# Last expert products of a vision tower in two PSUM banks, one query sum on VectorE, and a later load of token weights

## The chip, the cores and the metric

One Trainium2 chip runs the kernel on 8 cores at once. Each core computes 8 of the 64 images and talks to no other. The metric is the device time in microseconds (us) of the slowest core, as the median of several runs. TensorE (PE) multiplies, VectorE (DVE), ScalarE (ACT) and GpSimd (POOL) work on rows and tiles, SyncE (SP) issues most of the DMAs.

## The reference, cut to what matters

```python
h = _L0_tok_ref(x, ...)                      # 4 Fourier layers, 32 channels, 12 x 12 modes, then relu and 1 channel
h = h + _L0_attn_ref(_layernorm(h), ...)     # rotary q and k, decay mask, no softmax
h = h + _L0_ffn_ref(_layernorm(h), ...)      # 8 experts of 64 -> 128 -> 64, gelu, two largest gates
h = h + _L1_attn_ref(_layernorm(h), ...)     # relu scores, causal mask
h = h + _L1_ffn_ref(_layernorm(h), ...)      # below
...
out = tokens
for e in range(E):                           # E = 8, D = 64
    h = jax.nn.gelu(tokens @ w1[e] + b1[e], approximate=False)
    y = h @ w2[e] + b2[e]
    out = out + combine[:, e:e + 1] * y      # combine: 0 but for the two chosen experts of a token
```

An image is 64 tokens of 64 numbers here, so a core has 512 tokens: 4 tiles of 128 tokens, or 2 streams of 2 tiles.

## The kernel before, in words

The program is written by hand: one instruction list for each engine, in one block, ordered by counting semaphores. Nothing reorders it. A loop over the four Fourier layers (`for l in range(L)`) comes first. Then come attention, gate and experts, twice (`attention(n)`, `gate(n)`, `experts(n)`, n = 0 and 1).

In every layer TensorE mixes the modes into PSUM (`mix`, L752), turns the products to channels (`to_channels`, L767, which counts the semaphore `y_ps`) and goes on to the inverse and forward transforms (L781 to L891). The mode weights of a layer are loaded by SP while the layer before runs. Behind the third layer SP also loads the token weights: `split_x` (500 KB), `split_h` (512 KB, the second matrices of the experts) and `split_b` (4 KB, their biases), all counted by one semaphore `ld_split`. GpSimd waits for all three, then splits them into high and low f16 parts (L572 to L578), and after that folds the head's sums (L515 to L527), which VectorE takes up at L1336.

In the first attention the queries and keys are rotated: two products on VectorE (L1432) and a sum, of which VectorE makes the keys' half (L1435, `k_t`) and GpSimd the queries' half (L616, `q_t`), for stream 0 and then stream 1. TensorE multiplies them to scores (L1014) of stream 0, then fills with `keep_warm` (L637, products of zeros that nobody reads), then scores of stream 1. VectorE masks the scores (L1444) and TensorE forms the context (L1023).

Experts of n = 0 are eight products of 64 columns for each of 4 tiles. Experts of n = 1 are four products of 128 columns, each a pair of experts side by side. For each k TensorE writes the hidden values (`hidden(k)`, L1047 and L1048, two products of 512 columns), ScalarE applies gelu (L1200), and TensorE multiplies by the second matrix: a bias product over the whole bank (L1063) and then the tiles (L1068 in fp32; L1075 in f16 parts for some k of n = 0). The hidden values of k + 3 are made ahead of product k. VectorE multiplies the bank by the token's gate (`weight`, L1514) and adds the result to `tok` (`add`, L1526; `add_half`, L1560). In n = 1 GpSimd adds the two experts of the pairs k = 0 and 1 (L628), VectorE adds both halves of pairs 2 and 3 one by one. Twelve fills stand between experts 0 and attention 1 (`WARM_ADD`), and one ahead of the products of every `experts` (`WARM_EXPERTS`). At the end SP stores `tok`.

`s_block_diagonal`, `mode_weights` and `mode_products` in the rows are large buffers of the layers that the token part uses again for small tiles. `banks_a` to `banks_d` are the four pairs of PSUM banks: in the token part `T0, T1` are the halves of `banks_c`, `U0, U1` of `banks_d`, `G0, G1` of `banks_a` and `Q0, Q1` of `banks_b`.

Of the kernel before, what the change touches and what calls it, by code (L numbers as in the profile page):

```python
# [14 lines left out]
KYG, J4 = 3, 4  # L15
# [4 lines left out]
COLS = B * S  # L20
# [15 lines left out]
WARM_HEAD, WARM_ADD, WARM_ROPE, WARM_SCORES = 4, 12, 5, 2  # L36
# [241 lines left out]
def build_program(nc, d, out):  # L278
    f32 = mybir.dt.float32
    ALU, ACT, X_AXIS = mybir.AluOpType, mybir.ActivationFunctionType, mybir.AxisListType.X  # L280
    with ExitStack() as ctx:
# [44 lines left out]
        def turned(l, g):  # L326
# [15 lines left out]
        ld_token, ld_split, ld_last = sem("token_constants_loaded"), sem("token_weights_loaded"), sem("last_layer_loaded")  # L342
        ld_modes = [[sem(f"mode_weights{i}_{g}_loaded") for g in range(KYG)] for i in range(2)]
# [22 lines left out]
                                             "gate_step", "shifted", "tanh", "hid", "high", "low", "y", "prod", "pair", "sum", "memset", "inv")}  # L366
# [37 lines left out]
        def experts_of(n):  # L404

            return (E, D, 0) if n == 0 else (E // 2, 2 * D, E)

        with nc.Block() as block:
            @block.sync
            def _(sp):  # L410
# [23 lines left out]
                for l in range(L - 1):  # L434
                    for g in range(KYG):
                        for half in range(2):
                            behind_unit(l, 2 * g + half)
                            load_modes(l + 1, g, half)
                    behind_unit(l, OG - 2)
                    if l == 0:  # L440
                        for h in range(2):
                            for m in range(MID):
                                at = 64 * h + Y16 * m
                                sp.dma_start(t.acc[at:at + Y16].rearrange("p h n -> p (h n)"), d["x_head"][Y16 * h:Y16 * h + Y16]).then_inc(ld_img, 16)
                    elif l == 1:
                        sp.dma_start(t.pack["token"][:], d["token"]).then_inc(ld_token, 16)
                        behind_unit(l, OG - 1)
                        sp.dma_start(t.pack["last"][:], d["last"]).then_inc(ld_last, 16)
                    else:
                        for n in SPLITS:  # L450
                            sp.dma_start(t.split[n], d[n]).then_inc(ld_split, 16)


                sp.wait_ge(ts["sum"], SUMS + 6)
# [4 lines left out]
            def _(pool):  # L459
# [166 lines left out]
                for k in range(2):  # L626
                    pool.wait_ge(ts["prod"], E + k + 1)
                    P.tensor_tensor(t.prod[k][:, :, 0:D], t.prod[k][:, :, 0:D], t.prod[k][:, :, D:2 * D], ALU.add).then_inc(ts["pair"], 1)  # L628

            @block.tensor  # L630
            def _(pe):
# [358 lines left out]
                def attention(n):  # L990
# [18 lines left out]
                    for s in range(STREAMS):  # L1009
                        pe.wait_ge(ts["q"], STREAMS * n + s + 1)  # L1010
# [29 lines left out]
                def experts(n):  # L1040
# [12 lines left out]
                    pe.wait_ge(ts["lgc"], n + 1)  # L1053
                    keep_warm(WARM_EXPERTS, Q0)
                    for k in range(H):
# [5 lines left out]

                        o = Y_BANKS[k % Y_RING][:, 0:TILES * W].rearrange("p (t w) -> p t w", t=TILES)
# [26 lines left out]
            def _(act):  # L1089
# [118 lines left out]
                for n in range(2):  # L1208
# [11 lines left out]
                    experts(n)  # L1220

            @block.vector
            def _(dve):
# [201 lines left out]
                def attention(n):  # L1425
                    layernorm(2 * n)
                    for s in range(STREAMS):
                        part = slice(SC * s, SC * s + SC)
                        if n == 0:
# [5 lines left out]
                            V.tensor_tensor(t.k_t[:, part], t.rope_a[64:128, part], t.rope_b[64:128, part], ALU.add).then_inc(ts["k"], 1)  # L1435
                        else:
# [111 lines left out]
                weight(0, 7)  # L1548
# [25 lines left out]
                dve.wait_ge(ts["prod"], last)  # L1574
                for i in range(2):
                    add_half(3, i)
# [119 lines left out]
```

## Time and profile before

| what | us |
| --- | --- |
| median of 3 runs | 216.54 (216.17 to 216.75) |
| profiled execution, its own time | 217.33 |
| span of its slowest core, core 1 | 215.6 |
| spans of the eight cores | 213.1 to 215.6 |

The profiled execution is one run with the hardware profiler. Its own time is 1.7 us more than the span, from the first to the last instruction, and 0.79 us above the median of the runs. Mean granted TensorE clock of core 1 is 0.992 of full speed. All rows below are of core 1, and times in them count from the start of its span.

### The profile page before, as it was taken

What the parts mean: (1) busy time and instruction counts of PE and PEld (TensorE: products, weight loads), DVE (VectorE), ACT (ScalarE), POOL (GpSimd) and SP (SyncE); (2) the same over time, 40 slices, a digit from 0 to 9 for tenths busy, and PEclk for the clock granted to TensorE, in tenths of its full rate; (3) what the DMA queues carried; (4) which work ended last, traced back from release to release, by engine and by line L of the source; (5) the groups of instructions that cost most, each with busy time, mean ns of one, the idle gap of its engine ahead of it and who ended that gap; (6) DMA issues with size and microseconds to landing.
All of it is one profiled execution on the core that took longest, in us unless ns stands there. A gap on an engine that the chain in (4) does not pass through costs nothing.

```text
span 215.6 us, 8754 instructions; the slowest of 8 cores (213.1 to 215.6 us)
## 1 busy us (share of the span) xinstructions
PE 202.0 (94%) x3887; PEld 138.0 (64%) x3887; DVE 153.9 (71%) x369; ACT 122.9 (57%) x251; POOL 100.9 (47%) x109
## 2 busy tenths in 40 slices
PE   8969999999999999999989999899999998999991
PEld 3659855667885566778655686775444564776480
DVE  7374749973767997377599756676985777896775
ACT  2263649873755897275598835656854712913140
POOL 9800092460493147018044680799994332553320
PEclk9996999999999999999999999999999999999999
DMA  4980005750000467000037760000000000000001
GB/s 94 279 260 8 3 0 162 224 159 5 6 3 3 146 156 245 19 6 3 3 70 219 187 169 5 3 3 3 3 3 0 0 3 0 0 5 0 0 3 24
DMA packets 5289, 13.39 MB, mean 62 GB/s; under 512 B 1189, under 2 KB 1762, under 8 KB 5252
## 3 DMA queue, kind: packets, MB, share of 16 engines
q1 hardware_dynamic: 5166, 12.74, 20.7%
q8 instruction: 31, 0.51, 1.0%
q10 hardware_dynamic: 86, 0.09, 0.4%
q14 instruction: 6, 0.05, 0.1%
HBM read 12.70 MB, written 0.13 MB: 60 GB/s over the span
## 4 chain that ended last, share of the span: by engine, by line
PE 74%; DVE 8%; ACT 6%; DMA 5%; issue 3%; POOL 1%; SPq 1%; DVEq 0%
DMA mode_weights<-in_w_modes 5%; PE banks_a L827 4%; ACT r_h L1148 4%; PE banks_d L827 4%; PE banks_b L827 4%; PE banks_c L827 3%; PE banks_a L866 3%; PE banks_b L885 3%; PE banks_b L637 3%; PE banks_b L752 2%; PE banks_c L752 2%; PE banks_b L866 2%; PE banks_c L866 2%; PE banks_d L752 2%; DVE r_l L1310 2%
## 5 line engine op out<-in xcount | busy, mean ns | idle before, releaser
L507 POOL CAST gs_h<-mode_products 128x384 f16<-128x384 f32 x15 | 7.5, 503 | 26.4 <-ACT mode_products L1154 26.4
L1124 ACT ACTIVATE s_block_diagonal<-s_spectrum 32x384 f32<-32x384 f32 x24 | 12.6, 523 | 9.2 <-DVE s_spectrum L1255 5.7
L487 POOL TENSOR_TENSOR q_full<-pack_rest,q_w_spread 128x1024 f32<-128x1024 f32 x3 | 5.8, 1928 | 25.6 <-ACT q_w_spread L1139 15.8
L509 POOL TENSOR_TENSOR gs_l<-mode_products,gs_h 128x384 f16<-128x384 f32 x15 | 15.0, 1001 | 1.2
L637 PE MATMUL banks_b<-zeros 128*128 128x512 f16 x59 | 15.0, 381 | 0.0
L587 POOL TENSOR_TENSOR s_block_diagonal<-s_block_diagonal,minus_half 128x2 f32<-128x2 f32 x8 | 5.5, 693 | 17.1 <-DVE s_block_diagonal L1380 17.1
L1186 ACT ACTIVATE s_block_diagonal<-banks_c 64x256 f16<-64x256 f32 x8 | 2.9, 376 | 17.2 <-PE banks_c L986 17.1
L1310 DVE SCALAR_TENSOR_TENSOR r_l<-banks_a,r_h 128x512 f16<-128x512 f32 x16 | 10.3, 683 | 2.7 <-ACT r_h L1148 2.6
L1310 DVE SCALAR_TENSOR_TENSOR r_l<-banks_d,r_h 128x512 f16<-128x512 f32 x16 | 10.3, 683 | 2.1 <-ACT r_h L1148 2.0
L1310 DVE SCALAR_TENSOR_TENSOR r_l<-banks_b,r_h 128x512 f16<-128x512 f32 x16 | 10.3, 683 | 1.5 <-ACT r_h L1148 1.3
L1310 DVE SCALAR_TENSOR_TENSOR r_l<-banks_c,r_h 128x512 f16<-128x512 f32 x16 | 10.3, 683 | 1.5 <-ACT r_h L1148 1.3
L1148 ACT ACTIVATE r_h<-banks_a 128x512 f16<-128x512 f32 x16 | 8.7, 595 | 3.7 <-PE banks_a L827 3.7
L1148 ACT ACTIVATE r_h<-banks_d 128x512 f16<-128x512 f32 x16 | 8.7, 604 | 3.3 <-PE banks_d L827 3.3
L1148 ACT ACTIVATE r_h<-banks_c 128x512 f16<-128x512 f32 x16 | 8.7, 604 | 1.8 <-PE banks_c L827 1.8
L1148 ACT ACTIVATE r_h<-banks_b 128x512 f16<-128x512 f32 x16 | 8.7, 604 | 1.8 <-PE banks_b L827 1.8
L827 PE MATMUL banks_b<-t_h,pack_half 32*128 32x512 f16 x64 | 9.4, 377 | 0.0
L827 PE MATMUL banks_c<-t_h,pack_half 32*128 32x512 f16 x64 | 9.4, 377 | 0.0
L1258 DVE COPY s_block_diagonal<-s_spectrum 32x384 f32<-32x384 f32 x24 | 8.7, 361 | 0.8
L637 PE MATMUL banks_d<-zeros 128*128 128x512 f16 x22 | 7.8, 452 | 0.9 <-DVE zeros L1225 0.9
L637 PEld LDWEIGHTS banks_b<-zeros 128*128 128x128 f16 x59 | 5.7, 103 | 4.6
L515 POOL TENSOR_TENSOR head_sums<-head_sums,d_spectrum 128x512 f32<-128x512 f32 x4 | 5.0, 1266 | 7.0 <-ACT d_spectrum L1144 7.0
L1200 ACT ACTIVATE mode_weights<-banks_c,pack_token 128x512 f32<-128x512 f32 x9 | 6.1, 690 | 2.5 <-PE banks_c L1048 2.5
(430 smaller groups left out, 730.5 us busy)
## 6 DMA issues: line engine op xcount, KB each, us to landing
mode_weights<-in_w_modes SPq DMA_DIRECT2D x18, 384.0 KB, 3.9
mode_weights<-in_w_modes SPq DMA_DIRECT2D x3, 768.0 KB, 10.0
head_acc<-in_x_head SPq DMA_DIRECT2D x8, 64.0 KB, 2.2
mode_weights<-in_split_h SPq DMA_DIRECT2D x1, 512.0 KB
mode_weights<-in_split_x SPq DMA_DIRECT2D x1, 500.0 KB
pack_token<-in_token SPq DMA_DIRECT2D x1, 362.0 KB, 3.2
pack_half<-in_half SPq DMA_DIRECT2D x1, 312.0 KB, 4.1
pack_last<-in_last SPq DMA_DIRECT2D x1, 256.0 KB, 3.7
```

Source lines behind the costliest of these rows:

```text
L507: P.tensor_copy(y_spectrum(t, 0, n), t.g_full[n]).then_inc(gp_high, 1)
L509: P.tensor_tensor(y_spectrum(t, 1, n), t.g_full[n], y_spectrum(t, 0, n), ALU.subtract).then_inc(gp_low, 1)
L637: mm(bank, t.zeros[:].broadcast_to((128, 128)), t.zeros[:].broadcast_to((128, COLS)), start=True, stop=True)
L752: last = mm(o[:, :, j], t.s_bd[:, g, j, 2 * x3 + p], t.modes[l % 2][:, g, j, 2 * x3 + p], start=True, stop=True)
L827: last = mm(u_banks(l, n)[i], w, t.t1[a][own, n // 2 % 2, k], start=(step == 0), stop=(step == 5))
L866: last = mm(q_banks(l)[y][64 * i:64 * i + 64], t.q[b][own, l % 2, 2 * n + i].rearrange("p m y -> p (m y)"), t.r[a][own, n, i], start=(n == ...
L885: last = mm(QB[r][64 * j:64 * j + 64], t.q_last[b][own, 2 * p + i].rearrange("p m y -> p (m y)"), t.r[a][own, 2 * p + j, i], start=(p + i ...
L1124: A(placed(t, g, k), spread(t, g, k), cp).then_inc(bd_act, 1)
L1148: A(t.r[0][:, n, h], u_banks(l, n)[h], ACT.Relu).then_inc(r_high, 1)
L1200: last = A(t.hid[:, k % HID], HID_BANKS[k % RING], ACT.Gelu, bias=bias)
L1258: V.tensor_copy(placed(t, g, k), spread(t, g, k)).then_inc(bd_dve, 1)
L1310: V.scalar_tensor_tensor(t.r[1][:, n, h], u_banks(l, n)[h], 0.0, t.r[0][:, n, h], ALU.max, ALU.subtract).then_inc(r_low, 1)
```

## The change

It has four parts.

1. **Loads.** SP issues `split_x` where it did, under a semaphore of its own. `split_h` and `split_b` are issued only once `to_channels` of the fourth layer is done. GpSimd waits for them only ahead of the second matrices.
2. **Queries.** VectorE makes the query sum of stream 1 behind the key sum of stream 1, and GpSimd keeps that of stream 0 alone. The fills between the scores go from two to one.
3. **Last expert of n = 0.** Product k = 7 is made in two banks, tiles 0 and 1 in `Q1`, tiles 2 and 3 in `T0`. ScalarE weights the first (two activations of 128x64), VectorE the second.
4. **Experts of n = 1.** Product k = 0 comes ahead of `hidden(3)`, and the fill is gone. Products 1 to 3 are each made in two banks, with a bias product for each. ScalarE weights the left halves (four activations of 128x64 each), VectorE the right. Both halves of pair 0 are added by VectorE, GpSimd adds up pairs 1 and 2, VectorE pair 3.

```diff
-WARM_HEAD, WARM_ADD, WARM_ROPE, WARM_SCORES = 4, 12, 5, 2
+WARM_HEAD, WARM_ADD, WARM_ROPE, WARM_SCORES = 4, 12, 5, 1
...
+        def last_banks(k):
+            return (Y_BANKS[k], (None, T1, U0, Q0)[k])
...
-                        for n in SPLITS:
+                        sp.dma_start(t.split["split_x"], d["split_x"]).then_inc(ld_split_x, 16)
+                        sp.wait_ge(y_ps, L * KYG)
+                        for n in ("split_h", "split_b"):
                             sp.dma_start(t.split[n], d[n]).then_inc(ld_split, 16)
...
-                pool.wait_ge(ld_split, 48)
+                pool.wait_ge(ld_split_x, 16)
                 step(P.tensor_copy(t.w64_h[0:64], c["w64"]))
                 step(P.tensor_copy(t.w64_h[64:128], c["w64"]))
                 step(P.tensor_tensor(t.w64_l[0:64], c["w64"], t.w64_h[0:64], ALU.subtract))
+                pool.wait_ge(ld_split, 32)
...
-                for s in range(STREAMS):
-                    pool.wait_ge(ts["rope"], 2 * (s + 1))
-                    P.tensor_tensor(t.q_t[:, SC * s:SC * s + SC], t.rope_a[0:64, SC * s:SC * s + SC], t.rope_b[0:64, SC * s:SC * s + SC], ALU.add).then_inc(ts["q"], 1)
+                pool.wait_ge(ts["rope"], 2)
+                P.tensor_tensor(t.q_t[:, 0:SC], t.rope_a[0:64, 0:SC], t.rope_b[0:64, 0:SC], ALU.add).then_inc(ts["q"], 1)
...
-                for k in range(2):
+                for k in (1, 2):
                     pool.wait_ge(ts["prod"], E + k + 1)
+                    pool.wait_ge(ts["half_weighted"], k + 1)
...
+                    if n == 1:
+                        mm(Y_BANKS[0].rearrange("p (t w) -> p t w", t=TILES), t.ones[:], t.b2hl[:, n, None, 0:W].broadcast_to((128, TILES, W)), start=True, stop=False)
+                        pe.wait_ge(ts["high"], base + 1)
+                        for tile in range(TILES):
+                            last = mm(Y_BANKS[0][:, W * tile:W * tile + W], t.hid[:, 0, 128 * tile:128 * tile + 128], c["w2_1"][:, 0:W], start=False, stop=(tile == TILES - 1))
+                        last.then_inc(ts["y"], 1)
+                        hidden(3)
+                        for k in range(1, H):
+                            pe.wait_ge(ts["high"], base + k + 1)
+                            for i, done in enumerate((ts["left_half"], ts["y"])):
+                                o = last_banks(k)[i][:, 0:TILES // 2 * W].rearrange("p (t w) -> p t w", t=TILES // 2)
+                                mm(o, t.ones[:], t.b2hl[:, n, None, k * W:(k + 1) * W].broadcast_to((128, TILES // 2, W)), start=True, stop=False)
+                                for tile in range(TILES // 2):
+                                    at = 128 * (TILES // 2 * i + tile)
+                                    last = mm(o[:, tile], t.hid[:, k, at:at + 128], c["w2_1"][:, k * W:(k + 1) * W], start=False, stop=(tile == TILES // 2 - 1))
+                                last.then_inc(done, 1)
+                        return
...
+                act.wait_ge(ts["prod"], E + 1)
+                for k in range(1, E // 2):
+                    act.wait_ge(ts["left_half"], k + 1)
+                    bank = last_banks(k)[0]
+                    for i in range(2):
+                        for tile in range(TILES // 2):
+                            last = A(t.prod[k][:, tile, D * i:D * i + D], bank[:, 2 * D * tile + D * i:2 * D * tile + D * i + D], cp, scale=t.wgt[:, tile, 2 * k + i:2 * k + i + 1])
+                    last.then_inc(ts["half_weighted"], 1)
...
+                            if s == 1:
+                                V.tensor_tensor(t.q_t[:, part], t.rope_a[0:64, part], t.rope_b[0:64, part], ALU.add).then_inc(ts["q_by_dve"], 1)
...
-                weight(0, 7)
+                dve.wait_ge(ts["y"], E)
+                right = slice(TILES // 2, TILES)
+                V.tensor_tensor(weighted(t, 0, E - 1)[:, right], T0[:, 0:TILES // 2 * D].rearrange("p (t d) -> p t d", t=TILES // 2),
+                                t.wgt[:, right, E - 1:E].broadcast_to((128, TILES // 2, D)), ALU.mult).then_inc(ts["prod"], 1)
+                products[0] += 1
+                dve.wait_ge(ts["half_weighted"], 1)
                 add(0, 7, 8)
...
                 weight(1, 0)
-                weight(1, 1)
+                dve.wait_ge(ts["prod"], E + 1)
+                add_half(0, 0)
+                add_half(0, 1)
+                weight_right(1)
+                weight_right(2)
                 dve.wait_ge(ts["pair"], 4)
-                add_half(0, 0)
-                last = weight(1, 2)
+                add_half(1, 0)
+                weight_right(3)
                 dve.wait_ge(ts["pair"], 5)
-                add_half(1, 0)
-                dve.wait_ge(ts["prod"], last)
                 add_half(2, 0)
-                last = weight(1, 3)
-                add_half(2, 1)
-                dve.wait_ge(ts["prod"], last)
-                for i in range(2):
-                    add_half(3, i)
+                dve.wait_ge(ts["prod"], E + 4)
+                dve.wait_ge(ts["half_weighted"], 4)
+                V.tensor_tensor(t.prod[3][:, :, 0:D], t.prod[3][:, :, 0:D], t.prod[3][:, :, D:2 * D], ALU.add).then_inc(ts["right_pair"], 1)
+                dve.wait_ge(ts["right_pair"], 1)
+                add_half(3, 0)
```

`weight_right(k)` multiplies tiles 2 and 3 of product k (128x256) by their gates. The lines of the changed file differ from those of before, so in the listings below the rows are to be matched by their tiles.

On TensorE, in the last experts, before the change (L1047 and L1048 are `hidden`, L637 a fill, L1063 the bias product, L1068 the tiles of one product):

```order
L1048 MATMUL banks_d<-s_block_diagonal,w_l 128x512
L637 MATMUL banks_b<-zeros 128x512
L1047 MATMUL banks_c<-s_block_diagonal,w_h 128x512
L1048 MATMUL banks_c<-s_block_diagonal,w_l 128x512
L1063 MATMUL banks_d<-b2hl,ones 128x512
L1068 MATMUL banks_d<-mode_weights 128x128 x4
L1063 MATMUL banks_a<-b2hl,ones 128x512
L1068 MATMUL banks_a<-mode_weights 128x128 x4
```

At the same place in the changed program (L1058 and L1059 are `hidden`, L1067 and L1077 bias products, L1070 and L1080 tiles):

```order
L1059 MATMUL banks_d<-s_block_diagonal,w_l 128x512
L1067 MATMUL banks_d<-b2hl,ones 128x512
L1070 MATMUL banks_d<-mode_weights 128x128 x4
L1058 MATMUL banks_c<-s_block_diagonal,w_h 128x512
L1059 MATMUL banks_c<-s_block_diagonal,w_l 128x512
L1077 MATMUL banks_a<-b2hl,ones 128x256
L1080 MATMUL banks_a<-mode_weights 128x128 x2
L1077 MATMUL banks_c<-b2hl,ones 128x256
L1080 MATMUL banks_c<-mode_weights 128x128 x2
```

The first product moved ahead of the fourth hidden pair, the fill is gone, and the second product stands in two halves.

On VectorE, the last seven instructions of the program before (L1514 is `weight`, L1560 is `add_half`):

```order
L1514 TENSOR_TENSOR mode_weights<-banks_d,s_block_diagonal 128x512
L1514 TENSOR_TENSOR mode_weights<-banks_a,s_block_diagonal 128x512
L1560 TENSOR_TENSOR tok<-tok,mode_weights 128x256
L1514 TENSOR_TENSOR mode_weights<-banks_a,s_block_diagonal 128x512
L1560 TENSOR_TENSOR tok<-tok,mode_weights 128x256 x2
L1514 TENSOR_TENSOR mode_weights<-banks_b,s_block_diagonal 128x512
L1560 TENSOR_TENSOR tok<-tok,mode_weights 128x256 x3
```

The same place in the changed program (L1574 is `weight`, L1633 `weight_right`, L1625 `add_half`, L1649 the sum of pair 3):

```order
L1574 TENSOR_TENSOR mode_weights<-banks_d,s_block_diagonal 128x512
L1625 TENSOR_TENSOR tok<-tok,mode_weights 128x256 x2
L1633 TENSOR_TENSOR mode_weights<-banks_c,s_block_diagonal 128x256
L1633 TENSOR_TENSOR mode_weights<-banks_d,s_block_diagonal 128x256
L1625 TENSOR_TENSOR tok<-tok,mode_weights 128x256
L1633 TENSOR_TENSOR mode_weights<-banks_b,s_block_diagonal 128x256
L1625 TENSOR_TENSOR tok<-tok,mode_weights 128x256
L1649 TENSOR_TENSOR mode_weights<-mode_weights 128x4x64
L1625 TENSOR_TENSOR tok<-tok,mode_weights 128x256
```

Three of the four products of 128x512 became products of 128x256, two additions now stand behind the first product, and what follows the last product is three instructions as before, one of them the sum of the last pair.

## Rows read from the trace of the kernel before

**Rows 1.** The page: busy time, share of the span, instructions

```profile
PE 202.0 (94%) x3887; PEld 138.0 (64%) x3887; DVE 153.9 (71%) x369; ACT 122.9 (57%) x251; POOL 100.9 (47%) x109
```

**Rows 2.** The chain that ended last, from 186 us: start, length, what

```profile
192.17 2.62 PE banks_b L637 x12
...
205.64 0.22 PE banks_b L637
...
206.28 0.22 PE banks_d L1063
206.50 0.89 PE banks_d L1068 x8
```

**Rows 3.** Timeline of the first attention: start, length, engine, line, tiles, [idle before]

```profile
174.81 0.42 DVE L1435 TENSOR_TENSOR s_block_diagonal<-s_block_diagonal 64x256 f32<-64x256 f32 x1
174.85 0.96 POOL L616 TENSOR_TENSOR s_block_diagonal<-s_block_diagonal 64x256 f32<-64x256 f32 x1 [0.28 <-DVE s_block_diagonal L1432]
...
175.29 0.61 PE L637 MATMUL banks_b<-zeros 128*128 128x512 f16 x2
...
175.86 0.71 PE L1014 MATMUL banks_d<-s_block_diagonal 64*128 64x128 f32 x4
...
176.50 1.24 PE L1023 MATMUL banks_a<-s_block_diagonal 128*128 128x64 f32 x8
```

**Rows 4.** Timeline from the last expert of n = 0 on

```profile
192.00 2.78 PE L637 MATMUL banks_b<-zeros 128*128 128x512 f16 x12
192.55 0.42 DVE L1514 TENSOR_TENSOR mode_weights<-banks_b,s_block_diagonal 128x256 f32<-128x256 f32 x1
...
194.27 0.47 DVE L1353 TENSOR_TENSOR s_block_diagonal<-tok,s_block_diagonal 128x128 f32<-128x128 f32 x2
```

**Rows 5.** Timeline of TensorE's weight loads at the same place

```profile
194.59 0.36 PEld L986 LDWEIGHTS banks_c<-pack_token,s_block_diagonal 128*64 128x64 f32 x4 [0.30 <-DVE s_block_diagonal L1353]
```

**Rows 6.** Timeline of the last experts

```profile
206.62 0.19 DVE L1502 TENSOR_TENSOR s_block_diagonal<-s_block_diagonal 128x32 f32<-128x32 f32 x1
206.80 0.69 ACT L1200 ACTIVATE mode_weights<-banks_c,pack_token 128x512 f32<-128x512 f32 x1
...
207.53 0.69 DVE L1514 TENSOR_TENSOR mode_weights<-banks_d,s_block_diagonal 128x512 f32<-128x512 f32 x1 [0.72 <-PE banks_d L1068]
...
208.30 0.72 POOL L628 TENSOR_TENSOR mode_weights<-mode_weights 128x256 f32<-128x256 f32 x1 [4.81 <-DVE mode_weights L1514]
...
211.71 1.41 DVE L1560 TENSOR_TENSOR tok<-tok,mode_weights 128x256 f32<-128x256 f32 x3
```

**Rows 7.** The four gated ScalarE copies of the first attention

```profile
173.67 0.93 ACT L1217 ACTIVATE s_block_diagonal<-banks_b,s_block_diagonal 128x64 f32<-128x64 f32 x4 [1.14 <-PE banks_b L1006]
```

**Rows 8.** Timeline: one GpSimd and one VectorE instruction that overlap

```profile
188.46 1.16 POOL L607 TENSOR_TENSOR mode_products<-mode_weights,mode_products 128x512 f16<-128x512 f32 x1
...
188.81 1.09 DVE L1526 TENSOR_TENSOR tok<-tok,mode_weights 128x256 f32<-128x256 f32 x1
```

**Rows 9.** DMA issues: how many, KB each, median us to landing

```profile
mode_weights<-in_w_modes SPq DMA_DIRECT2D x18, 384.0 KB, 3.9
```

**Rows 10.** Timeline of TensorE at the end of `to_channels` of layer four

```profile
139.33 1.51 PE L767 MATMUL banks_d<-pack_comb,mode_products 128*128 128x128 f16 x24
```

**Rows 11.** Timeline of GpSimd: the second matrices' split, the end of the fold

```profile
146.85 0.61 POOL L577 CAST w_0h<-mode_weights 128x512 f16<-128x512 f32 x1
...
161.76 2.35 POOL L527 TENSOR_TENSOR head_acc<-head_acc,d_spectrum 128x1024 f32<-128x1024 f32 x1
```

**Rows 12.** Timeline of VectorE where it takes up the folded sums

```profile
167.32 1.08 DVE L1336 TENSOR_TENSOR head_acc<-head_acc,banks_b 128x256 f32<-128x256 f32 x3 [0.81 <-PE banks_b L885]
```

**Rows 13.** DMA view, 12 to 18 us: packets, MB, share of the engines

```profile
q1 hardware_dynamic: 440, 1.06, 56.8%
q8 instruction: 2, 0.03, 2.3%
```

**Rows 14.** Timeline of TensorE in the first layer's mix

```profile
16.55 1.70 PE L752 MATMUL banks_b<-mode_weights,s_block_diagonal 128*64 128x64 f32 x48 [1.94 <-issue]
```

More of the change, by code:

```diff
@@ L342, in build_program @@
         ld_token, ld_split, ld_last = sem("token_constants_loaded"), sem("token_weights_loaded"), sem("last_layer_loaded")
+        ld_split_x = sem("projection_weights_loaded")
         ld_modes = [[sem(f"mode_weights{i}_{g}_loaded") for g in range(KYG)] for i in range(2)]
@@ L365, in build_program @@
         ts = {n: sem("token_" + n) for n in ("bn_a", "bn_b", "moments", "var", "dev", "rstd", "x", "tr", "xh", "xl", "qk", "rope", "q", "k", "v", "vc", "sc", "att", "ctx", "h", "lg", "lgc",
-                                             "gate_step", "shifted", "tanh", "hid", "high", "low", "y", "prod", "pair", "sum", "memset", "inv")}
+                                             "left_half", "half_weighted", "right_pair", "q_by_dve", "gate_step", "shifted", "tanh", "hid", "high", "low", "y", "prod", "pair", "sum", "memset", "inv")}
         stored = sem("output_stored")
@@ L449, in _ @@
                     else:
-                        for n in SPLITS:
+                        sp.dma_start(t.split["split_x"], d["split_x"]).then_inc(ld_split_x, 16)
+                        sp.wait_ge(y_ps, L * KYG)
+                        for n in ("split_h", "split_b"):
                             sp.dma_start(t.split[n], d[n]).then_inc(ld_split, 16)
-                sp.wait_ge(ts["sum"], SUMS + 6)
+                sp.wait_ge(ts["sum"], SUMS + 5)
                 sp.dma_start(out.rearrange("(q h) x y -> (h x) q y", h=BH), t.tok[:]).then_inc(stored, 16)
@@ L1009, in attention @@
                     for s in range(STREAMS):
-                        pe.wait_ge(ts["q"], STREAMS * n + s + 1)
+                        if n == 0 and s == 1:
+                            pe.wait_ge(ts["q_by_dve"], 1)
+                        else:
+                            pe.wait_ge(ts["q"], n + s + 1)
                         pe.wait_ge(ts["k"], STREAMS * n + s + 1)
@@ L1060, in experts @@
                             pe.wait_ge(ts["prod"], base + k - Y_RING + 1)
+                        if n == 0 and k == E - 1:
+                            for i, done in enumerate((ts["left_half"], ts["y"])):
+                                o = (Q1, T0)[i][:, 0:TILES // 2 * D].rearrange("p (t w) -> p t w", t=TILES // 2)
+                                pe.wait_ge(ts["high"], E - 1 + i)
+                                mm(o, t.ones[:], t.b2hl[:, 0, None, D * k:D * k + D].broadcast_to((128, TILES // 2, D)), start=True, stop=False)
+                                pe.wait_ge(ts["high"], E)
+                                for tile in range(TILES // 2):
+                                    at = 128 * (TILES // 2 * i + tile)
+                                    last = mm(o[:, tile], t.hid[:, k % HID, at:at + 128], c["w2_0"][:, D * k:D * k + D], start=False, stop=(tile == TILES // 2 - 1))
+                                last.then_inc(done, 1)
+                            continue
                         o = Y_BANKS[k % Y_RING][:, 0:TILES * W].rearrange("p (t w) -> p t w", t=TILES)
@@ L1220, in _ @@
                     experts(n)
+                    if n == 0:
+                        act.wait_ge(ts["prod"], 4)
+                        act.wait_ge(ts["left_half"], 1)
+                        for tile in range(TILES // 2):
+                            last = A(weighted(t, 0, E - 1)[:, tile], Q1[:, D * tile:D * tile + D], cp, scale=t.wgt[:, tile, E - 1:E])
+                        last.then_inc(ts["half_weighted"], 1)
[4 more added lines that the diff above has]
+                    for i in range(2):
+                        for tile in range(TILES // 2):
+                            last = A(t.prod[k][:, tile, D * i:D * i + D], bank[:, 2 * D * tile + D * i:2 * D * tile + D * i + D], cp, scale=t.wgt[:, tile, 2 * k + i:2 * k + i + 1])
+                    last.then_inc(ts["half_weighted"], 1)
             @block.vector
@@ L1561, in add_half, with weight_right @@
                     sums[0] += 1
-                weight(1, 0)
-                weight(1, 1)
+                def weight_right(k):
+                    dve.wait_ge(ts["y"], E + k + 1)
+                    right = slice(TILES // 2, TILES)
+                    y = last_banks(k)[1][:, 0:COLS // 2].rearrange("p (t e d) -> p t e d", t=TILES // 2, e=2)
+                    V.tensor_tensor(t.prod[k][:, right].rearrange("p t (e d) -> p t e d", e=2), y,
+                                    t.wgt[:, right, 2 * k:2 * k + 2, None].broadcast_to(tuple(y.shape)), ALU.mult).then_inc(ts["prod"], 1)
+                weight(1, 0)
+                dve.wait_ge(ts["prod"], E + 1)
[3 more added lines that the diff above has]
+                weight_right(2)
                 dve.wait_ge(ts["pair"], 4)
-                add_half(0, 0)
-                last = weight(1, 2)
+                add_half(1, 0)
+                weight_right(3)
                 dve.wait_ge(ts["pair"], 5)
-                add_half(1, 0)
-                dve.wait_ge(ts["prod"], last)
                 add_half(2, 0)
-                last = weight(1, 3)
-                add_half(2, 1)
-                dve.wait_ge(ts["prod"], last)
-                for i in range(2):
-                    add_half(3, i)
+                dve.wait_ge(ts["prod"], E + 4)
[3 more added lines that the diff above has]
+                add_half(3, 0)
 def slab(bank, q):
```

## The prediction

> **What bounds the kernel now.** I read the page first: TensorE is busy for 94% of the span and no other engine above 71% [rows 1]. That share contains fills, which compute nothing, so it doesn't say what a change is worth. The chain of waits does, from the end backward. Of the parts that the change touches, the reader is to see four places in it.
>
> At the end, VectorE closes the kernel: three additions, 1.41 us, run to 213.12 behind the last `weight` [rows 6]. The last product on TensorE is ready before that. The chain gives 0.22 us for a bias product and 0.89 for the tiles, 1.11 together, and the first bias product begins at 206.28 [rows 2], so four products end at about 210.72. From there to 213.12 there are 2.4 us of VectorE alone: a `weight` and three additions. Ahead of the products a fill of 0.22 us lies on the chain, at 205.64 [rows 2]. VectorE is ready at 206.81 (206.62 and 0.19) and idle for 0.72 us until 207.53 [rows 6]: it first has too little work, then too much.
>
> Between the two expert blocks, the chain runs through twelve fills, 2.62 us from 192.17 [rows 2], and not through VectorE, which in the same time weights, adds and normalizes [rows 4].
>
> In the first attention, GpSimd's query sum of stream 1 ends at 175.81 (174.85 and 0.96), and the scores of stream 1 begin at 175.86 [rows 3].
>
> **Part 1, the loads: 0.** The load before had no waiter at GpSimd: the second matrices' split began at 146.85, right when its turn came [rows 11]. Now `split_h` is issued when `to_channels` of layer four ends, 140.84 (139.33 and 1.51) [rows 10]. A load of 384 KB lands 3.9 us after its issue [rows 9]; 512 KB by proportion take 5.2, so it lands at about 146.1, with the 4 KB behind it perhaps 0.6 later. GpSimd comes to it at 146.85, so its stall is 0 to 0.5 us. What is queued behind it, the head's fold, ends at 164.11 and is taken up at 167.32 [rows 11, 12]. These 3.2 us hide the stall; without them the whole head would be late by it. `split_x` keeps its place. SP has only the final store behind the new wait. Nothing on the chain waited for these loads before, so I take no gain either.
>
> **Part 2, the queries: -0.19.** VectorE makes the key sum from 174.81 to 175.23 in 0.42 us; the query sum has the same shape and directly follows, so it ends at about 175.65. TensorE has one fill less: two took 0.61 us from 175.29 [rows 3], one leaves the engine free before 175.65. So the scores of stream 1 begin at about 175.67, not 175.86. Behind them everything follows in the same steps, the context at 176.31 for 176.50 [rows 3]. The mask of stream 0 waits behind the new sum on VectorE; it would end at about 176.07, still ahead of the context that needs it. Bounds: 0, if the sum takes GpSimd's 0.96 us, and -0.25.
>
> **Part 3, the last expert of n = 0: 0.** VectorE weights 128x128 in place of 128x256, which takes 0.42 us [rows 4]. Two products of 128x128 took 0.47 together [rows 4], so about 0.13 us are saved. ScalarE's two copies cost half of 0.93 [rows 7] and lie beside VectorE's earlier additions. But the gain meets the fills. The twelve fills begin at 192.00, and their 2.78 us reach to 194.78; the transposes' weights load at 194.59 when VectorE's first deviation arrives [rows 4, 5]. The two came together within 0.05 us. With VectorE 0.13 earlier the fills decide alone, and TensorE has one more bias product of half the size. I take 0; bounds -0.13 (fills are no bound) and +0.05.
>
> **Part 4, the last experts: -0.94.** I rebuild the end in the old times. TensorE: without the fill the first bias product begins at 205.64, tiles end at 206.75 (0.22 + 0.89). `hidden(3)` takes as much as two products of 512 columns, 0.43, to 207.18. Then each half product takes 0.555: left halves end at 207.74, 208.85 and 209.96, right halves at 208.29, 209.40 and 210.51. The three bias products more have half the columns each, so I add no time; an upper bound is 0.1 us each for their weights.
>
> VectorE: the first `weight` starts at 206.83, when it comes free, and takes 0.69 [rows 6], to 207.52. Two dependent additions at 0.47 each (1.41 / 3 [rows 6]) end at 208.42. Right half 1: 0.42 [rows 4], to 208.84. Right half 2 waits for TensorE, 209.45 to 209.88. ScalarE: the gelu of k = 2 ran from 206.80 for 0.69 [rows 6]; gelu 3 now waits for the later `hidden(3)` and ends at 207.9. Four copies take 0.93 [rows 7], so the left halves are done at 208.83, 209.78 and 210.9. GpSimd sums pair 1 from 208.9 in 0.72 [rows 6], to 209.65. VectorE adds it from 209.85 to 210.27, weights right half 3 from 210.58 to 211.0, adds pair 2 by 211.39 (GpSimd's sum of it ends by 210.9), sums pair 3 by 211.73 and adds it, another 0.45, by 212.18. Against 213.12 that is -0.94. Of it 0.21 comes from TensorE, whose last tile ends at 210.51 and not 210.72, and 0.73 from VectorE, which needs 1.67 us behind that tile and not 2.4. Bounds: -1.1 with steps back to back, -0.5 with the collision below.
>
> **One rule weighed.** When an addition of VectorE met a GpSimd instruction of two SBUF operands it took 1.09 us, ending 0.28 after GpSimd [rows 8], for 0.42 to 0.47 otherwise. This place exists again: GpSimd's sum of pair 2 and VectorE's addition of pair 1 both become possible at about 209.9. I take VectorE first, since its addition doesn't wait for its own last instruction's result, while GpSimd's does.
> The Trainium skill, "SBUF — State Buffer", section "SBUF: two separate sides", says the same as a rule: the port pair that the two engines share is an exclusive lock, and whoever starts second is blocked for the whole instruction. The trace agrees, by 1.09 against 0.42.
>
> **The sum.** 0 - 0.19 + 0 - 0.94 = -1.13 us. The profiled execution took 217.33 us, so it would be 216.20. The median of the runs was 216.54, 0.79 less; the same difference gives 215.41. I predict 215.4, 0.5% faster. No change over 0.3%, 0.65 us, can be told from none by a measurement of this kernel.
>
> **Rivals.**
> - *The gain of the end is about halved by the port* (0.17). If GpSimd's sum of pair 2 starts first, at 209.9, it ends at 210.65; the addition ends 0.28 later, at 210.93, the last right half starts then, not at 210.58, and the end comes 0.35 later. With a slip of 0.1 or 0.2 by the extra weight loads the gain is 0.6: 215.95. For it speaks the row of 1.09 us, against it the order of release.
> - *The change does almost nothing* (0.13). ScalarE's chain could be the new bound: its third set of copies ends at 210.9, 0.8 us ahead of its use at 211.35 or less. If a copy out of PSUM beside TensorE's writes takes 0.35 us instead of 0.23, twelve take 1.4 us more, the last set ends at 212.3, and with a sum and an addition behind it the end is 213.2: -0.1 with part 2, 216.4. Against it speaks that the four copies of the first attention read PSUM in 0.93 while TensorE ran [rows 7].
> - *Slower, by starved instructions* (0.07). In the first layer TensorE stood for 1.94 us in the midst of a mix, waiting for nothing that the profile shows [rows 14]. In the six microseconds around it 1.06 MB of data and two packets of instructions moved [rows 13]. Part 1 puts 516 KB into a stretch of layer four that had none. If TensorE's next instructions are held up once behind them for that whole time, the sum turns to +0.8: 217.35. It decides for slower from a stall of 1.8 us on, and for no change from 0.5 us. Against it: the loads land before the inverse transform begins, and that stretch issues few instructions while it fills.
> The Trainium skill, "Runtime: NRT & Kernel Launch", under "Instruction fetch mechanics", says that the sequencer fetches its next page by its own DMA queue while the current one runs. The two instruction packets of those rows agree with it; that a data load delays them no row shows by itself.
> - *More than forecast* (0.1). The fills prove no bound and the later load frees a stall: -1.5, 215.0.
>
> **How the numbers follow.** The forecast, 215.1 to 215.75, has 0.53. With the rivals of 215.0, 215.95 and most of 216.4, the range 214.8 to 216.4 leaves out about 0.13 and what the fresh runs' own spread may add. Faster: 0.53 and 0.1, half of the first rival and a little of the second, 0.74. Same: 0.2. Slower: 0.06.
>
> **What would show it.** In the changed profile: the scores of stream 1 start 0.44 us after VectorE's key sum of stream 1 ends, not 0.63; the fills between the expert blocks stay on the chain, and the first transposes come no earlier than the twelve fills allow; VectorE's first `weight` of the last experts starts with almost no idle time; the last `weight_right` ends under 0.6 us after TensorE's last tile; and from TensorE's last tile to the store's issue there are about 1.7 us. GpSimd's split of the second matrices starts near 146.9. I am wrong if ScalarE's copies take over 0.3 us each, if an addition near the end takes about 1 us, or if TensorE shows a new stall between 141 and 150 us.

## The result and the profile after

Over 20 runs each the medians are 217.09 us before and 216.42 us after (both include disturbed runs, which the ratio leaves out). The ratio is 0.9955, 95% interval 0.9935 to 0.9974: 0.45% faster, about 0.98 us, for a forecast of 0.9948 (215.41 to 216.54). The absolute 216.42 lies 0.02 us above the range's end of 216.4, because the kernel before measured 0.55 us more here than in the three runs that the range started from.

So small a difference can't be placed from run times, and not from spans either: the slowest core's went from 215.6 to 214.9 us, and which core it is changed. I therefore cut each core's timeline at VectorE's and SP's own instructions, from VectorE's first addition of the head (L1336 before, L1394 after) to the issue of the store. Medians of the eight cores, in us; any two cores differ by at most 0.03 in a stage:

| stage | before | after | difference |
| --- | --- | --- | --- |
| channel products of layer four to the head's first addition | 27.73 | 27.73 | 0 |
| to the key sum of stream 1 | 7.49 | 7.49 | 0 |
| to the first addition to `tok` (part 2) | 2.39 | 2.26 | -0.13 |
| to the first gated product | 9.53 | 9.53 | 0 |
| to the statistics of the second block (part 3) | 6.74 | 6.67 | -0.07 |
| to its router logits (part 3, fills) | 10.90 | 11.03 | +0.13 |
| to the first gated product of n = 1 (part 4) | 3.17 | 2.52 | -0.65 |
| to the store's issue (part 4) | 5.61 | 5.25 | -0.36 |
| head's first addition to the store's issue | 45.83 | 44.74 | -1.09 |

The forecast of the last row was -1.13. What lies ahead of the head's first addition is mostly the layer loop, and it isn't as even: the cores reach that addition at 164.9 to 167.3 us before and at 165.7 to 167.8 after. This spread is about twice the gain, in both kernels, and it is why run times place nothing.

The page of the kernel after, in answer to [rows 1]: busy time, share, instructions.

```profile
PE 201.4 (94%) x3889; PEld 137.7 (64%) x3889; DVE 153.3 (71%) x370; ACT 126.1 (59%) x265; POOL 100.0 (47%) x108
```

Its largest change is ScalarE's, with 14 instructions and 3.2 us more to do.

The chain that ended last after the change, in answer to [rows 2] (start, length, what):

```profile
192.59 2.62 PE banks_b L645 x12
...
206.05 0.22 PE banks_d L1067
206.27 0.89 PE banks_d L1070 x8
...
210.48 0.46 PE banks_b L1080 x4
```

The twelve fills are still on it. The fill ahead of the last products is gone. TensorE's last tile ends at 210.94.

The first attention after, in answer to [rows 3]. VectorE makes both sums of stream 1, and the second scores (L1025 at 176.23) follow the second:

```profile
175.30 0.42 DVE L1493 TENSOR_TENSOR s_block_diagonal<-s_block_diagonal 64x256 f32<-64x256 f32 x1
175.75 0.42 DVE L1495 TENSOR_TENSOR s_block_diagonal<-s_block_diagonal 64x256 f32<-64x256 f32 x1
175.79 0.39 PE L645 MATMUL banks_b<-zeros 128*128 128x512 f16 x1
...
176.23 0.71 PE L1025 MATMUL banks_d<-s_block_diagonal 64*128 64x128 f32 x4
```

Between the blocks, in answer to [rows 4, 5], first all engines, then the weight loads:

```profile
192.43 2.78 PE L645 MATMUL banks_b<-zeros 128*128 128x512 f16 x12
...
192.92 0.28 DVE L1610 TENSOR_TENSOR mode_weights<-banks_c,s_block_diagonal 128x128 f32<-128x128 f32 x1
...
194.56 0.47 DVE L1411 TENSOR_TENSOR s_block_diagonal<-tok,s_block_diagonal 128x128 f32<-128x128 f32 x2
...
195.05 0.60 PE L994 MATMUL banks_c<-pack_token,s_block_diagonal 128*64 128x128 f32 x4
```

```profile
194.88 0.50 PEld L994 LDWEIGHTS banks_c<-pack_token,s_block_diagonal 128*64 128x64 f32 x4 [0.17 <-DVE s_block_diagonal L1411]
```

The weights of the transposes load at 194.88, and the product waits for the fills until 195.05. VectorE has been early by that 0.17 us.

The last experts, in answer to [rows 6]:

```profile
207.04 0.19 DVE L1562 TENSOR_TENSOR s_block_diagonal<-s_block_diagonal 128x32 f32<-128x32 f32 x1
...
207.30 0.69 DVE L1574 TENSOR_TENSOR mode_weights<-banks_d,s_block_diagonal 128x512 f32<-128x512 f32 x1
...
208.02 0.88 DVE L1625 TENSOR_TENSOR tok<-tok,mode_weights 128x256 f32<-128x256 f32 x2
...
208.25 1.98 ACT L1277 ACTIVATE mode_weights<-banks_a,s_block_diagonal 128x64 f32<-128x64 f32 x8
...
210.19 0.41 DVE L1625 TENSOR_TENSOR tok<-tok,mode_weights 128x256 f32<-128x256 f32 x1
...
210.37 0.83 POOL L636 TENSOR_TENSOR mode_weights<-mode_weights 128x256 f32<-128x256 f32 x1 [0.32 <-DVE mode_weights L1633]
210.41 0.93 ACT L1277 ACTIVATE mode_weights<-banks_b,s_block_diagonal 128x64 f32<-128x64 f32 x4 [0.19 <-PE banks_b L1080]
210.97 0.42 DVE L1633 TENSOR_TENSOR mode_weights<-banks_b,s_block_diagonal 128x256 f32<-128x256 f32 x1 [0.35 <-PE banks_b L1080]
211.31 0.42 DVE L1625 TENSOR_TENSOR tok<-tok,mode_weights 128x256 f32<-128x256 f32 x1
211.64 0.42 DVE L1649 TENSOR_TENSOR mode_weights<-mode_weights 128x256 f32<-128x256 f32 x1
212.09 0.42 DVE L1625 TENSOR_TENSOR tok<-tok,mode_weights 128x256 f32<-128x256 f32 x1
212.54 0.40 SPq L462 DMA_DIRECT2D out<-tok  x1
```

VectorE starts with 0.07 us of idle time where it had 0.72. Its last `weight_right` starts 0.03 us behind TensorE's last tile, and from that tile to the end of the last addition, 212.51, it takes 1.57 us for 2.40 before. In the kernel before, the last `weight` started at 211.11, 0.4 us behind the last tile, since VectorE was still at two earlier additions:

```profile
210.25 0.94 DVE L1560 TENSOR_TENSOR tok<-tok,mode_weights 128x256 f32<-128x256 f32 x2
211.11 0.68 DVE L1514 TENSOR_TENSOR mode_weights<-banks_b,s_block_diagonal 128x512 f32<-128x512 f32 x1
```

So of the 0.83 us that are saved behind the tile, 0.36 are this backlog, and 0.47 are the shorter last four instructions, the product and the three behind it.

The loads after: SP's issues, then the DMA view from 139 to 149 us in 40 slices of 0.25 us, then GpSimd.

```profile
141.35 0.33 SPq L458 DMA_DIRECT2D mode_weights<-in_split_h  x1
141.73 0.38 SPq L458 DMA_DIRECT2D mode_weights<-in_split_b  x1
```

```profile
GB/s 0 0 0 0 0 0 0 0 0 0 66 0 0 197 98 164 311 295 344 295 147 148 49 33 16 16 0 0 0 66 0 0 0 0 0 0 0 0 0 0
```

```profile
143.29 3.98 POOL L581 TENSOR_TENSOR w_l<-mode_weights,w_h 64x2000 f16<-64x2000 f32 x1
147.33 0.61 POOL L585 CAST w_0h<-mode_weights 128x512 f16<-128x512 f32 x1
```

The traffic ends at about 145.5 us, 1.8 us ahead of GpSimd, which doesn't wait. The 66 in slices 11 and 30 are lone packets of instructions.

### The profile page after: what moved, and what is told of

Read it like the earlier page. It is cut to its first block, busy times and chain, and to the rows that moved or that the text cites. A ratio compares the mean times of both kernels' runs of the same rounds, so it can differ in the third digit from the quotient of the medians.

```text
span 214.9 us, 8779 instructions; the slowest of 8 cores (212.9 to 214.9 us)
## 1 busy us (share of the span) xinstructions
PE 201.4 (94%) x3889; PEld 137.7 (64%) x3889; DVE 153.3 (71%) x370; ACT 126.1 (59%) x265; POOL 100.0 (47%) x108
## 4 chain that ended last, share of the span: by engine, by line
PE 76%; DVE 9%; ACT 6%; issue 3%; DMA 2%; POOL 1%; ACTq 0%; DVEq 0%
PE banks_a L835 4%; ACT r_h L1189 4%; PE banks_d L835 4%; PE banks_b L835 4%; PE banks_c L835 3%; PE banks_a L874 3%; PE banks_b L760 3%; PE banks_b L893 3%; PE banks_c L760 2%; DMA pack_rows<-in_rows 2%; PE banks_a L760 2%; PE banks_b L874 2%; PE banks_c L874 2%; PE banks_d L760 2%; PE banks_b L645 2%
## 5 line engine op out<-in xcount | busy, mean ns | idle before, releaser
L645 PE MATMUL banks_b<-zeros 128*128 128x512 f16 x57 | 14.4, 381 | 0.0
L760 PE MATMUL banks_b<-mode_weights,s_block_diagonal 128*64 128x64 f32 x144 | 6.4, 251 | 3.2 <-issue 3.2
```

Of the source, the lines that this page charges most:

```text
L645: mm(bank, t.zeros[:].broadcast_to((128, 128)), t.zeros[:].broadcast_to((128, COLS)), start=True, stop=True)
L760: last = mm(o[:, :, j], t.s_bd[:, g, j, 2 * x3 + p], t.modes[l % 2][:, g, j, 2 * x3 + p], start=True, stop=True)
```

## The experiments

My theory: four independent parts, of which part 4 carries the gain by shortening VectorE's work behind the last tile, part 3 is hidden by the fills, and part 1 by slack at both ends. The rivals: part 1 or the layer loop takes part in the result, for better or worse; the earlier start of VectorE alone pays; VectorE and not the fills decides between the blocks. "The length" below is the last row of the table above, 45.83 us before and 44.74 after.

**Part 1 alone.**

```diff
+                        sp.dma_start(t.split["split_x"], d["split_x"]).then_inc(ld_split_x, 16)
+                        sp.wait_ge(y_ps, L * KYG)
+                        for n in ("split_h", "split_b"):
...
-                pool.wait_ge(ld_split, 48)
+                pool.wait_ge(ld_split_x, 16)
```

> The kernel before with part 1 alone: the second matrices and biases of the experts are loaded behind the channel products of layer four. Theory (the loads are hidden on both sides): the time is that of before within its noise; from VectorE's channel products of layer four to its first addition of the head it stays 27.73 us, from there to the store's issue 45.83 us; GpSimd's split of the second matrices starts up to 0.5 us later than 7.9 us after its first split. Rival (TensorE is starved of instructions behind the load): the 27.73 us grow by 0.5 to 2 us on some cores.

The length is 45.84, and the stage from layer four's channel products to the head's first addition is 27.73 us on every one of the eight cores. GpSimd's two splits are as far apart as before, 7.88 us:

```profile
138.86 1.85 POOL L575 CAST w_h<-mode_weights 64x2000 f16<-64x2000 f32 x1
...
146.74 0.61 POOL L581 CAST w_0h<-mode_weights 128x512 f16<-128x512 f32 x1
```

The ratio is 1.0019 (0.9999 to 1.0040). The stage with the loads isn't longer, and the cores don't reach the head's first addition later either (164.5 to 167.2 us for 164.9 to 167.3), so I put these 0.2% down to chance; the interval just includes 1.

**Part 2 alone.**

```diff
-WARM_HEAD, WARM_ADD, WARM_ROPE, WARM_SCORES = 4, 12, 5, 2
+WARM_HEAD, WARM_ADD, WARM_ROPE, WARM_SCORES = 4, 12, 5, 1
...
+                            if s == 1:
+                                V.tensor_tensor(t.q_t[:, part], t.rope_a[0:64, part], t.rope_b[0:64, part], ALU.add).then_inc(ts["q_by_dve"], 1)
```

> The kernel before with part 2 alone: VectorE makes the query sum of stream 1, one fill fewer between the scores. Theory: the context product comes 0.13 us earlier, as in the changed kernel, and 45.83 us from the head's first addition to the store's issue become 45.70; all later steps keep their lengths. Rival (the fill was the cause and the sum would do as well on GpSimd): can be told by where the second scores start; if they start right behind the fill and not behind the sum, the sum wasn't the wait.

The length is 45.69, and only the stage to the first addition to `tok` changed, 2.39 to 2.26. In the weight loads' timeline the scores are released by VectorE's query sum, not by the end of the fill:

```profile
174.78 0.52 PEld L1016 LDWEIGHTS banks_d<-s_block_diagonal 64*128 64x128 f32 x4 [0.34 <-DVE s_block_diagonal L1439]
```

In the kernel before it was GpSimd's query sum that released them, so by this row one fill fewer would have brought nothing by itself:

```profile
175.86 0.52 PEld L1014 LDWEIGHTS banks_d<-s_block_diagonal 64*128 64x128 f32 x4 [0.46 <-POOL s_block_diagonal L616]
```

**Part 3 alone.**

```diff
-                weight(0, 7)
+                V.tensor_tensor(weighted(t, 0, E - 1)[:, right], T0[:, 0:TILES // 2 * D].rearrange("p (t d) -> p t d", t=TILES // 2),
+                                t.wgt[:, right, E - 1:E].broadcast_to((128, TILES // 2, D)), ALU.mult).then_inc(ts["prod"], 1)
+                dve.wait_ge(ts["half_weighted"], 1)
```

with the two half products on TensorE and the two copies on ScalarE.

> The kernel before with part 3 alone: the eighth expert of n = 0 in two banks, ScalarE weighting one. Theory (the twelve fills decide when the next block begins): VectorE reaches the statistics about 0.07 us earlier, and TensorE, with one bias product more, begins the next transposes about 0.06 us later, so 45.83 us become 45.89. Rival (VectorE decides): 45.83 become 45.70 to 45.76.

The length is 45.89: 0.07 less to the statistics, 0.13 more from there to the router's logits. Alone, part 3 makes this stretch slower. The weights of the transposes load at 193.38 and the product runs at 193.55, 0.17 us apart as in the kernel after; counted from VectorE's product of k = 6, the fills begin 0.06 us later, behind the second bias product.

**Part 4 alone.** The diff is that of the change, without parts 1 to 3.

> The kernel before with part 4 alone: first product ahead of the fourth hidden pair, no fill, the other three in two banks with ScalarE weighting half. Theory: nearly all of the gain is here, 45.83 us from the head's first addition to the store's issue become 44.80 to 44.82, and the ratio to before is 0.995. Rival (the gain depends on parts 2 and 3): 45.2 or more.

The length is 44.82, ratio 0.9968 (0.9950 to 0.9985). The four parts add up without a remainder: 0.01 - 0.14 + 0.06 - 1.01 = -1.08 for -1.09 measured together.

**The order of part 4 without the split.**

```diff
-                    keep_warm(WARM_EXPERTS, Q0)
+                    if n == 0:
+                        keep_warm(WARM_EXPERTS, Q0)
                     for k in range(H):
-                        if k + RING < H:
+                        if n == 0 and k + RING < H:
                             hidden(k + RING)
+                        if n == 1 and k == 1:
+                            hidden(3)
```

> The kernel before with only two things of part 4: no fill ahead of the last experts, and product 0 ahead of the fourth hidden pair. VectorE weights all banks whole, as before. Theory (the gain is mostly VectorE's work behind the last tile): VectorE's first product starts 0.65 us earlier, but the store's issue only 0.2 to 0.35 us earlier, since a whole product and three additions still follow TensorE's last tile. So 45.83 us from the head's first addition to the store's issue become 45.5 to 45.6. Rival (the earlier start is what pays): 45.1 or less.

The length is 45.62. VectorE's first product starts 0.65 us earlier, as in the whole part, but its last product and three additions still follow TensorE's last tile:

```profile
210.96 0.68 DVE L1517 TENSOR_TENSOR mode_weights<-banks_b,s_block_diagonal 128x512 f32<-128x512 f32 x1
211.56 1.40 DVE L1563 TENSOR_TENSOR tok<-tok,mode_weights 128x256 f32<-128x256 f32 x3
212.99 0.40 SPq L455 DMA_DIRECT2D out<-tok  x1
```

The last product starts 0.4 us behind the last tile, as before. The 0.21 us of this run are about the length of the fill on the chain, 0.22 [rows 2], and I put them down to it; the fill and the order weren't run apart. The other 0.80 of part 4 are what it takes from behind the last tile. They belong to everything that this run leaves out: the two banks, ScalarE's share, and the additions that stand earlier or go to GpSimd. These weren't run one by one. An earlier start of VectorE with its list of instructions left as it was is worth nothing.

**GpSimd first at the shared operands.**

```diff
                 dve.wait_ge(ts["pair"], 4)
+                dve.wait_ge(ts["prod"], E + 3)
+                V.memset(t.zeros[:], 0.0).then_inc(ts["right_pair"], 1)
+                dve.wait_ge(ts["right_pair"], 1)
                 add_half(1, 0)
```

> The changed kernel, with VectorE's addition of pair 1 held back until its own product of right half 2 is complete and a memset of 128x1 is done, so that GpSimd's sum of pair 2 starts first. Theory (the two engines lock each other out for whole instructions): the addition takes about 0.8 to 1.0 us instead of 0.42 and the end comes 0.3 to 0.5 us later, 44.74 us become 45.05 to 45.25. Rival (no lock; the 1.09 us of before had another reason): the addition takes 0.42 and the end comes at most 0.1 us later.

The length is 45.06, 0.32 more. GpSimd started first, and the addition took 0.87 us:

```profile
210.22 0.72 POOL L636 TENSOR_TENSOR mode_weights<-mode_weights 128x256 f32<-128x256 f32 x1 [0.33 <-DVE mode_weights L1633]
210.27 0.06 DVE L1644 MEMSET zeros<- 128x1 f16 x1
210.36 0.87 DVE L1625 TENSOR_TENSOR tok<-tok,mode_weights 128x256 f32<-128x256 f32 x1
```

It ended at 211.23, 0.29 us behind GpSimd's end at 210.94; the pair of [rows 8] ended 0.28 us apart. In the changed kernel VectorE is first, at 210.19, and its addition takes 0.41; GpSimd's sum takes 0.83 for 0.72. Holding the addition back costs nothing by itself: at 0.41 us, it would have ended by 210.77, and TensorE's last tile is ready at 210.78. The rival of the prediction was real in its price (0.35 forecast, 0.32 measured). What keeps it away in the changed kernel is that VectorE starts 0.18 us ahead of GpSimd. The Trainium skill, "SBUF — State Buffer", section "SBUF: two separate sides", calls the ports that the two engines share an exclusive lock in which the second is blocked. Both runs agree that the second waits, with 0.87 us for VectorE and 0.83 for GpSimd; the full price doesn't show, as each second instruction ends less than its own length behind the first (0.29 us for 0.41, and 0.60 for 0.72).

**One fill fewer between the blocks.** `WARM_ADD` 11 for 12 in the changed kernel.

> The changed kernel with eleven fills instead of twelve between the expert blocks. Theory (the fills hide what VectorE saves in part 3): the next transposes start 0.13 to 0.18 us earlier, 44.74 us become 44.58. Rival (VectorE decides there): no change.

The length is 44.61; the stage to the router's logits is 10.90 for 11.03. The weight loads now follow VectorE, and nothing holds the product back:

```profile
193.57 0.36 PEld L994 LDWEIGHTS banks_c<-pack_token,s_block_diagonal 128*64 128x64 f32 x4 [0.39 <-DVE s_block_diagonal L1411]
```

So the fills decided in the changed kernel, and what part 3 saves was lost to them. The 0.13 us are part 3's 0.07 on VectorE and the 0.06 that its second bias product costs TensorE.

**Fewer fills at three places.** `WARM_EXPERTS` is the fill ahead of the products of n = 0, `WARM_SHORT` counts those ahead of the second attention's scores.

```diff
-WARM_SHORT, WARM_TURN, WARM_EXPERTS = 2, 3, 1
-WARM_HEAD, WARM_ADD, WARM_ROPE, WARM_SCORES = 4, 12, 5, 1
+WARM_SHORT, WARM_TURN, WARM_EXPERTS = 1, 3, 0
+WARM_HEAD, WARM_ADD, WARM_ROPE, WARM_SCORES = 4, 11, 5, 1
```

> The changed kernel with eleven fills between the blocks, none ahead of the products of n = 0, and one instead of two ahead of the second attention's scores. Theory: each fill taken away lay on the chain, in part; the stages get shorter by 0.15, 0.14 to 0.2 and 0.05 to 0.1 us, 44.74 us become 44.3 to 44.4, and the ratio to the kernel before is 0.993. Rival (fewer fills cost TensorE's clock): the granted clock at the end falls below that of the changed kernel and the gain is lost.

The length is 44.33, 1.50 less than before; the ratio to the kernel before is 0.9936 (0.9910 to 0.9962). Against the changed kernel, the fill ahead of the products gave 0.06 us (0.14 to 0.2 expected), that of the second attention 0.22 (0.05 to 0.1 expected), and the one between the blocks 0.13. The clock didn't fall; its row on the page (tenths of full speed in 40 slices) is that of the kernels before and after:

```profile
PEclk9996999999999999999999999999999999999999
```

**The changed kernel again, and fewer fills without part 3.** Both ran on one chip.

> The changed kernel itself, timed on the same chip as the next one. From the head's first addition to the store's issue 44.74 us, ratio to the kernel before 0.995. If the layer loop of the changed kernel were slower, the ratio would be nearer to 1 while the 44.74 us stay.

> The changed kernel with part 3 undone and with the fewer fills of the run before (11, 0 and 1). Theory (part 3 costs TensorE 0.06 us and saves VectorE 0.07 to 0.13 where fills don't hide it): VectorE takes 0.07 us more to its statistics, and with eleven fills it decides, so 44.33 us become 44.40 to 44.46. Rival (TensorE still decides there): 44.27, better without part 3.

The changed kernel has 44.74 again, ratio 0.9961 (0.9939 to 0.9984). The version without part 3 has 44.41, ratio 0.9919 (0.9891 to 0.9947). By its timeline part 3 is worth 0.08 us once the fills are out of its way; by run times the two versions with fewer fills can't be told apart. The version with fewer fills and part 3 has the shortest timeline, and it was not timed against the changed kernel on one chip; it beats the changed kernel by 0.41 us of 44.74 in the timeline.

## Why the prediction was right, and where its steps were off

- **What bounds.** The four places lay where the rows put them: the end was VectorE's, the stretch between the blocks the fills', the second scores' wait the query sum. One reading was incomplete. The forecast took the 2.4 us behind the last tile for a `weight` and three additions; these took 2.01, from 211.11 to 213.12, and the rest was the backlog of two earlier additions. The rebuilt timeline removed it all the same, without naming it.
- **Part 1, forecast 0, measured 0.01.** The stall of 0 to 0.5 us didn't come. The size of one term was off: by proportion from 384 KB I had 5.2 us to landing, and the traffic of the 512 KB ended about 4.1 us after the issue. That no other large load ran beside it may be the reason; no run tests it. The cover of 3.2 us wasn't needed.
- **Part 2, forecast -0.19, measured -0.13.** The mechanism held, the size did not. I let the query sum start directly behind the key sum and end 0.84 us after that one's start; it started 0.45 us behind it and ended after 0.87, and the scores began 0.06 behind that end, not 0.02.
- **Part 3, forecast 0, measured +0.06.** Right that the gain meets the fills. The half-size bias product was taken as free in the middle value; it delays the fills by 0.06 us, just past the bound of +0.05. It is a small loss, not nothing. VectorE's saving was mis-sized too: 0.13 forecast, 0.07 measured. Its product got 0.14 us shorter, 0.28 for 0.42, but the addition behind it started only 0.08 us sooner.
- **Part 4, forecast -0.94, measured -1.01.** The step behind TensorE's last tile was mis-sized: 1.67 us forecast, 1.57 measured. The last product began 0.03 us behind the tile, not 0.07, and two independent instructions of VectorE stand 0.33 to 0.34 us apart in the rows, where I used 0.34 and 0.39. VectorE's first start came 0.65 earlier, for 0.70.
- **The sum.** -1.13 met -1.09 in the timeline with some luck: parts 2 and 3 gave 0.12 less and part 4 0.07 more, and the misses cancel in part.
- **The rivals.** The lock of the shared operands was told right in place and price. In the changed kernel VectorE starts first, so it costs GpSimd 0.11 us, and nothing at the end. ScalarE's copies took 0.23 to 0.25 us each (1.98 for eight, 0.93 for four), so it didn't become the bound; its last set, done at 211.34, is 0.3 us ahead of its use at 211.64. The forecast called this margin 0.8, which its own times don't give: from 210.9 to 211.35 it is 0.45. No new stall of TensorE shows between 141 and 150 us: the stage has 27.73 us on all cores. That the fills are no bound was wrong.

## What to carry to other kernels

Count what one engine still has to do behind another's last result; moving its work ahead of that result pays, starting it earlier alone does not (0.80 us here for the first; the second left only the 0.21 us of a removed fill). Look for fills on the chain before you shorten what runs beside them: they hid part 3's 0.07 us here, and removing three brought 0.4 us at the same granted clock. And where a change is worth less than runs can tell, cut the timelines at fixed instructions: the stages agreed within 0.03 us on eight cores.

## What was not expected of the hardware

TensorE's stop in the first layer, waiting for nothing that the profile shows, comes and goes among the cores, and each profile taken has it on one core at least. In the profile before it was 1.94 us on core 1 [rows 14], in that after 2.93 us on core 7, and each is the slowest core of its execution. The second row is of core 5 in the profile after:

```profile
17.22 2.01 PE L760 MATMUL banks_b<-mode_weights,s_block_diagonal 128*64 128x64 f32 x36 [2.93 <-issue]
```

```profile
16.45 1.67 PE L760 MATMUL banks_b<-mode_weights,s_block_diagonal 128*64 128x64 f32 x49 [2.12 <-issue]
```

But the length of the stop isn't its price. Core 5, with 2.12 us, is done with its first channel products (VectorE's first `y_spectrum_l`) at 19.93 us, in the midst of six other cores at 19.5 to 20.4, and its span, 213.2, is among the shortest. Core 7 comes there only at 22.20. In the run with GpSimd first, a stop of 1.75 us stands on a core of 213.8 us, and the slowest core, of 215.1, has one of 0.25. So a long stop can cost more than this change gains, and need not cost anything. What causes it, and what decides its price, was not tried. The load of 512 KB in layer four caused no such stop on any of the eight cores between 141 and 150 us.
